# Attention head sums moved to TensorE as transposes added in PSUM, with a feature-major result and new engine lists

**Trace summary.** The page is one execution under the profiler, slowest core; times in us unless marked ns, Lnnn a source line. Parts: engine busy times, 40 slices in busy tenths (PEclk is TensorE's granted clock), DMA queues, the critical chain, the costliest instruction groups (busy, mean ns, idle before and its releaser), DMA issues.

```text
span 123.2 us, 2015 instructions; the slowest of 8 cores (120.1 to 123.2 us)
## 1 busy us (share of the span) xinstructions
PE 96.3 (78%) x706; PEld 88.8 (72%) x706; DVE 83.0 (67%) x162; ACT 67.3 (55%) x181; POOL 67.2 (55%) x90
## 2 busy tenths in 40 slices
PE   5966299789608937964778989799999999999900
PEld 5942276769508936953667879799999999999900
DVE  0072299969999999979998997879945972100110
ACT  1225307997077216516689788688577533644320
POOL 4044069989996891587447658446643614521020
PEclk9999959999975699999999999999999999999995
DMA  1669971000000000000000000000000100100101
GB/s 62 121 146 320 274 264 72 6 0 0 0 0 3 0 3 0 5 0 3 0 0 0 0 5 0 0 0 0 5 0 0 43 5 5 43 0 0 48 0 48
DMA packets 3452, 4.56 MB, mean 37 GB/s; under 512 B 368, under 2 KB 2160, under 8 KB 3440
## 3 DMA queue, kind: packets, MB, share of 16 engines
q1 hardware_dynamic: 2864, 3.88, 10.4%
q10 hardware_dynamic: 576, 0.52, 1.8%
HBM read 3.88 MB, written 0.52 MB: 36 GB/s over the span
## 4 chain that ended last, share of the span: by engine, by line
PE 32%; DVE 10%; ACT 3%; POOL 3%; issue 3%; POOLq 1%; DVEq 0%; ACTq 0%
PE ffn_ps L965 7%; PE ffn_ps L963 7%; PE misc_ps L985 6%; PE qkv_ps L965 4%; PE qkv_ps L963 4%; DVE xn L774 2%; DVE attn_ps L729 2%; PE ffn_ps L939 2%; PE qkv_ps L939 1%; ACT attn_sq L574 1%; POOL arg_mid L404 1%; DVE gate_act L794 1%; POOL rstd_mid L410 1%; DVE gate_act L787 1%; PE misc_ps L845 1%
## 5 line engine op out<-in xcount | busy, mean ns | idle before, releaser
L841 PE MATMUL ffn_ps<-ident 128*128 128x128 f32 x138 | 20.3, 300 | 2.2 <-POOL ident L373 1.5
L841 PEld LDWEIGHTS ffn_ps<-ident 128*128 128x128 f32 x138 | 19.1, 214 | 3.1 <-POOL ident L373 1.5
L302 POOL TENSOR_TENSOR kv_prods<-qkv_sb 128x1024 f32<-128x1024 f32 x4 | 11.4, 2847 | 3.9 <-DVE qkv_sb L695 3.9
L610 ACT ACTIVATE h_act<-ffn_ps,columns_sb 128x256 f32<-128x256 f32 x21 | 9.9, 473 | 6.1 <-PE ffn_ps L965 6.0
L963 PE MATMUL ffn_ps<-gate_act_hi,h_hi 128*128 128x256 f32 x44 | 11.8, 295 | 0.0
L884 PE MATMUL attn_ps<-w_prods,ident 128*128 128x128 f32 x48 | 8.0, 321 | 4.5 <-DVE attn_u L743 4.5
L334 POOL TENSOR_TENSOR gate_act_lo<-gate_act,gate_act_hi 128x256 fp32r<-128x256 f32 x10 | 7.5, 754 | 7.0 <-ACT gate_act_hi L598 3.8
L334 POOL TENSOR_TENSOR h_act_lo<-h_act,h_act_hi 128x256 fp32r<-128x256 f32 x11 | 8.1, 741 | 5.8 <-DVE h_act_hi L799 4.1
L884 PEld LDWEIGHTS attn_ps<-w_prods,ident 128*128 128x128 f32 x48 | 7.4, 234 | 5.3 <-DVE attn_u L743 4.7
L965 PE MATMUL ffn_ps<-gate_act_lo,h_hi 128*128 128x256 f32 x44 | 11.2, 283 | 0.0
L963 PE MATMUL ffn_ps<-h_act_hi,h_hi 128*128 128x256 f32 x40 | 10.2, 284 | 0.0
(11 more groups left out here) (128 smaller groups left out, 303.3 us busy)
## 6 DMA issues: line engine op xcount, KB each, us to landing
h_full<-in_h_t SPq DMA_DIRECT2D x2, 1024.0 KB, 15.9
xs<-in_x ACTq DMA_DIRECT2D x4, 128.0 KB, 7.9
f_full<-in_f_t SPq DMA_DIRECT2D x1, 512.0 KB, 14.1
out<-x SPq DMA_DIRECT2D x4, 128.0 KB, 1.8
w_sb<-in_w SPq DMA_DIRECT2D x1, 320.0 KB, 12.0
wqk_sb<-in_wqk SPq DMA_DIRECT2D x1, 256.0 KB, 4.1
rows_sb<-in_rows SPq DMA_DIRECT2D x1, 134.0 KB, 8.8
columns_sb<-in_columns SPq DMA_DIRECT2D x1, 8.5 KB, 5.1
```

The lines of the kernel that those rows point to most:

```text
L302: compute.tensor_tensor(kv_prods[:, t % KV_RING, :].rearrange("p (e d h) -> p e d h", d=HD, e=HD), k_ap, v_ap, ALU.mult).then_inc(kv_prods ...
L610: nc.scalar.activation(act_full[name][:, p % 2, j, :], ffn_bank(name, p, j), ACT.Gelu, scale=scale[:, j:j + 1]).then_inc(full_ready[name], 1)
L841: nc.tensor.matmul(ffn_ps[:, FFN_BANKS - 1, 0:PT], ident[:, :], ident[:, :], start=True, stop=True)
```

**Timings so far.**

| | before |
|---|---|
| median of 3 runs | 124.14 us (lowest 123.48) |
| span of the profiled core | 123.2 us (the cores: 120.1 to 123.2) |
| TensorE matmuls | 96.3 us busy, 78% of the span, 706 instructions |
| VectorE | 83.0 us, 67%, 162 instructions |
| ScalarE | 67.3 us, 55%, 181 instructions |
| GpSimd | 67.2 us, 55%, 90 instructions |

**Reference program.**

```python
x = x + layernorm(attn(layernorm(x)))
x = x + layernorm(ffn(layernorm(x)))

def attn(x):                      # E = 128, H = 16 heads of HD = 8, SCALE = 1/8
    xn = rms(x, g1)
    Q, K, V = (einsum('bsf,ef->bse', xn, W).reshape(b, s, H, HD) for W in (Wq, Wk, Wv))
    Q1, Q2 = split(elu(Q), 2, axis=-1);  K1, K2 = split(elu(K), 2, axis=-1)
    kv1 = einsum('bshe,bshd->bsed', K1, V) * SCALE      # summed over the heads of one token
    kv2 = einsum('bshe,bshd->bsed', K2, V) * SCALE
    w = einsum('bshe,bsed->bshd', Q1, kv1) - lmb * einsum('bshe,bsed->bshd', Q2, kv2)
    w = (1 - 0.2) * rms(w, g2)    # over the 8 features of a head
    w = rms(w, g3) + w            # over the 128 features of a token
    return einsum('bsf,ef->bse', gelu(einsum('bse,fe->bsf', w, W1)), W2) + w

def ffn(x):                       # 128 -> 512 -> 512 -> 512 -> 128, ternary weights
    h = silu(lin(x, w1)) * lin(x, w2)
    h = gelu(lin(h, h1));  h = gelu(lin(h, h2))
    return lin(h, w3)
```

**Patch.** The attention is rewritten. `x` is normalised ahead of its transpose (`scale_in`), so the projections need no later scaling, and the weights are only reordered, not multiplied with a centring matrix. The sums over heads are TensorE transposes of eight 128x128 blocks of a product that are added in one PSUM bank (`added_transposes`); for `kv` a copy and a small matmul with a folding matrix, which holds `SCALE` and minus lambda, bring it back with tokens on partitions. VectorE reads V and `kv` from PSUM, GpSimd from copies made by ScalarE. The transposed sum is the attention's result with features on partitions: the root mean squares become matmuls with matrices of ones, with logarithm and exponential on ScalarE over 128x256 elements, and the result is used as it is by the MLP. All eight PSUM banks are one pool with a fixed list of uses. The fp32r weights are made by DMA in place of ScalarE and VectorE. The input loads are reordered, the 138 instructions that `keep_clock` makes become 78, the last pair is finished tile by tile with ScalarE's root, and all engine lists are new: the feed-forward net runs for pairs 0 and 1 and then for pairs 2 and 3, two pairs interleaved, some sums cut in parts.

```diff
--- before.py
+++ after.py
...
+    KV_PRODUCTS_ON_POOL = (1, 3, 5, 7)
+    W_PRODUCTS_ON_POOL = (3, 5, 7)
...
+    IDLE_MATMULS = {
+        ("x_t", 0): 14, ("qk", 0): 3, ("qk", 1): 4, ("kv_t", 0): 1, ("attn", 0): 2, ("token", 2): 5,
+        ("token", 3): 2, ("xn2_t", 0): 4, ("f1", 0, 0): 4,
+    }
...
         def take_kv_products(engine, compute, t):
...
             engine.wait_ge(elu_ready, p + 1)
-            if t >= KV_RING:
...
-            k_ap = qkv_sb[:, t, E:QK].rearrange("p (e h) -> p e h", h=H)[:, :, None, :].broadcast_to([PT, HD, HD, H])
-            v_ap = qkv_sb[:, t, QK:].rearrange("p (d h) -> p d h", h=H)[:, None, :, :].broadcast_to([PT, HD, HD, H])
...
-                                  k_ap, v_ap, ALU.mult).then_inc(kv_prods_ready[t], 1)
+            engine.wait_ge(v_ps, p + 1)
+            if t in KV_PRODUCTS_ON_POOL:
+                wait_v_copy(engine, t)
+                v = v_sb[:, t, :]
+            else:
+                for other in tiles(p):
+                    wait_v_copy(engine, other)
+                v = tile_of(bank("v", p), t)
+            k_ap = qk_sb[:, t, E:QK].rearrange("p (h e) -> p h e", h=H)[:, :, :, None].broadcast_to([PT, H, HD, HD])
+            v_ap = v.rearrange("p (h d) -> p h d", h=H)[:, :, None, :].broadcast_to([PT, H, HD, HD])
+            compute.tensor_tensor(prods[:, t, :].rearrange("p (h e d) -> p h e d", d=HD, e=HD), k_ap, v_ap, ALU.mult
+                                  ).then_inc(kv_prods_by_pool if t in KV_PRODUCTS_ON_POOL else kv_prods_by_dve, 1)
...
+        def take_copy_kv_t(engine, copy, p):
+            engine.wait_ge(kv_t_ps, PAIR * (p + 1))
+            copy(kv_t[:, columns_of(p)], bank("kv_t", p)[:, 0:PTOK]).then_inc(kv_t_ready[p], 1)
+        def kv_of(t):
+            return bank("kv", t // PAIR)[:, (t % PAIR) * KV:(t % PAIR + 1) * KV]
...
         def take_w_products(engine, compute, t):
...
-            engine.wait_ge(kv_ready, t + 1)
...
-                engine.wait_ge(attn_ready, t - W_RING + 1)
-            q_ap = qkv_sb[:, t, 0:E].rearrange("p (e h) -> p e h", e=HD)[:, :, :, None].broadcast_to([PT, HD, H, HD])
-            kv_ap = kv_sb[:, t, :].rearrange("p (e d) -> p e d", d=HD)[:, :, None, :].broadcast_to([PT, HD, H, HD])
...
+            if t in W_PRODUCTS_ON_POOL:
+                wait_kv_copy(engine, t)
+                kv = kv_sb[:, t, :]
+            else:
+                for other in tiles(p):
+                    wait_kv_copy(engine, other)
+                kv = kv_of(t)
+            q_ap = qk_sb[:, t, 0:E].rearrange("p (e h) -> p e h", e=HD)[:, :, :, None].broadcast_to([PT, HD, H, HD])
+            kv_ap = kv.rearrange("p (e d) -> p e d", d=HD)[:, :, None, :].broadcast_to([PT, HD, H, HD])
+            compute.tensor_tensor(prods[:, t, :].rearrange("p (e h d) -> p e h d", e=HD, h=H), q_ap, kv_ap, ALU.mult
+                                  ).then_inc(w_prods_by_pool if t in W_PRODUCTS_ON_POOL else w_prods_by_dve, 1)
+        def take_token_squares(engine, compute, p):
+            engine.wait_ge(attn_2_ready, p + 1)
+            at = columns_of(p)
+            compute.tensor_tensor(root_t[:, at], attn_2t[:, at], attn_2t[:, at], ALU.mult
+                                  ).then_inc(token_squares_ready[p], 1)
+        def take_token_gain(engine, compute, p):
+            engine.wait_ge(token_rstd_ready, p + 1)
+            engine.wait_ge(gain_columns_ready, 2)
+            at = columns_of(p)
+            compute.tensor_scalar(root_t[:, at], root_t[:, at], token_gain_col[:, 0:1], 1.0, ALU.mult, ALU.add
+                                  ).then_inc(token_gain_ready[p], 1)
+        def take_tokens(engine, compute, p):
+            engine.wait_ge(token_gain_ready[p], 1)
+            at = columns_of(p)
+            compute.tensor_tensor(attn_3t[:, at], attn_2t[:, at], root_t[:, at], ALU.mult
+                                  ).then_inc(attn_3t_ready[p], 1)
...
-            sp.dma_start(wqk1_sb[:, :], wqk1).then_inc(wqk1_loaded, 16)
-            sp.dma_start(columns_sb[:, :], columns).then_inc(columns_loaded, 16)
+            sp.dma_start(xs[:, pair(0), :], x_v[:, pair(0), :]).then_inc(x_loaded[0], 16)
+            sp.dma_start(wqkv, wqk1[:, 0:3 * E]).then_inc(wqkv_loaded, 16)
             sp.dma_start(rows_sb[:, :], rows.partition_broadcast(PT)).then_inc(rows_loaded, 16)
+            sp.dma_start(xs[:, pair(3), :], x_v[:, pair(3), :]).then_inc(x_loaded[3], 16)
             sp.dma_start(w23_sb[:, :, :], w23.rearrange("(k p) o -> p k o", p=PT)).then_inc(w23_loaded, 16)
+            sp.dma_start(w1, wqk1[:, 3 * E:4 * E]).then_inc(w1_loaded, 16)
             sp.dma_start(w_full["f12"][:, :], w_dram["f12"]).then_inc(w_loaded["f12"], 16)
             for n in names[1:]:
                 sp.dma_start(w_full[n][:, :].rearrange("p (k o) -> p k o", k=NC), w_dram[n]).then_inc(w_loaded[n], 16)
-            for p in range(PAIRS):
+            for n in names:
+                sp.wait_ge(w_loaded[n], 16)
+                sp.dma_start(w_hi[n][:, :].bitcast(f32), w_full[n][:, :]).then_inc(w_hi_ready[n], 16)
...
+            def v_copy(t):
+                act.wait_ge(v_ps, t // PAIR + 1)
+                copy(v_sb[:, t, :], tile_of(bank("v", t // PAIR), t)).then_inc(v_copied, 1)
+            def copy_kv_t(p):
+                take_copy_kv_t(act, copy, p)
+            def kv_copy(t):
+                act.wait_ge(kv_ps, t // PAIR + 1)
+                copy(kv_sb[:, t, :], kv_of(t)).then_inc(kv_copied, 1)
...
+            def head_ln(p):
...
+                    act.wait_ge(small_ready, 4)
+                act.wait_ge(head_ps, p + 1)
+                nc.scalar.activation(root_t[:, columns_of(p)], bank("head", p)[:, 0:PTOK], ACT.Ln, bias=eps_col[:, 0:1]
+                                     ).then_inc(head_ln_ready, 1)
+            def head_exp(p):
                 act.wait_ge(head_ln_ready, p + 1)
-                nc.scalar.activation(head_rstd[:, pair(p), :], head_ln[:, pair(p), :], ACT.Exp, scale=-0.5
+                nc.scalar.activation(root_t[:, columns_of(p)], root_t[:, columns_of(p)], ACT.Exp, scale=-0.5
                                      ).then_inc(head_rstd_ready, 1)
...
+            def token_exp(p):
+                act.wait_ge(token_ln_ready, p + 1)
+                nc.scalar.activation(root_t[:, columns_of(p)], root_t[:, columns_of(p)], ACT.Exp, scale=-0.5
+                                     ).then_inc(token_rstd_ready, 1)
...
+            def last_rstd(t):
+                act.wait_ge(stats_ready["ffn"], PAIRS + t % PAIR)
+                nc.scalar.activation(ln_arg["ffn"][:, t:t + 1], ln_ss["ffn"][:, t:t + 1], ACT.Ln, scale=1.0 / E,
+                                     bias=ln_eps_col[:, 0:1]).then_inc(last_ln_ready, 1)
+                act.wait_ge(last_ln_ready, t % PAIR + 1)
+                nc.scalar.activation(ln_rstd["ffn"][:, t:t + 1], ln_arg["ffn"][:, t:t + 1], ACT.Exp, scale=-0.5
+                                     ).then_inc(last_rstd_ready, 1)
...
+            def scale_in(p):
+                dve.wait_ge(rstd_ready["in"], p + 1)
+                for t in tiles(p):
+                    last = nc.vector.tensor_scalar(xn[:, t, :], xs[:, t, :], in_stats[:, t, 0:1],
+                                                   ln_rstd["in"][:, t:t + 1], ALU.subtract, ALU.mult)
+                last.then_inc(x_scaled, 1)
...
             def elu(p):
...
-                                               ).then_inc(elu_ready, 1)
+                nc.vector.scalar_tensor_tensor(qk_sb[:, pair(p), :].rearrange("p t c -> p (t c)"), exp_part[:, p % 2, :],
+                                               -1.0, bank("qk", p), ALU.add, ALU.max).then_inc(elu_ready, 1)
...
-            def kv_sums(t):
-                dve.wait_ge(kv_prods_ready[t], 1)
-                sums = nc.vector.tensor_reduce(kv_sb[:, t, :], kv_prods[:, t % KV_RING, :].rearrange("p (g h) -> p g h", h=H),
-                                               X_AXIS, ALU.add)
-                if t not in W_SUMS_ON_DVE:
...
-            def w_sums(t):
...
-                dve.wait_ge(w_prods_ready[t], 1)
-                nc.vector.tensor_reduce(tile_of(attn_ps, t), w_prods[:, t % W_RING, :].rearrange("p (e g) -> p g e", e=HD),
-                                        X_AXIS, ALU.add).then_inc(attn_ready, 1)
...
+            def heads(p):
...
+                    dve.wait_ge(gain_columns_ready, 2)
+                dve.wait_ge(head_rstd_ready, p + 1)
+                nc.vector.scalar_tensor_tensor(attn_2t[:, columns_of(p)], bank("attn", p)[:, 0:PTOK], head_gain[:, 0:1],
+                                               root_t[:, columns_of(p)], ALU.mult, ALU.mult).then_inc(attn_2_ready, 1)
...
+            def last_final(t):
+                dve.wait_ge(last_rstd_ready, t % PAIR + 1)
+                add_normalised(t).then_inc(out_ready, 1)
...
-            kv_sums(1); elu(1); weights_high(0); w23_sum_of(); w_products(1); kv_products(2); kv_sums(2); elu(2)
```

(99 more changed lines are left out.)

846 lines of the change are left out of this document (388 added, 458 removed), and 23 rows, old and new, of tables (BANK_USES, FFN_USES).

**After the run.** Change in run time: -14.1%.

| | before | after |
|---|---|---|
| median of 4 runs | 124.02 us | 106.25 us (106.00 to 106.54) |
| ratio, 95% interval | | 0.8585 (0.8553 to 0.8617) |
| span of the profiled core | 123.2 us | 104.7 us (the cores: 102.7 to 104.7) |
| granted TensorE clock, mean, by core | 0.939 to 0.970 | 0.981 to 0.994 |

The change makes the kernel 14% faster, 17.8 us. One of the four runs of the kernel before took 500.9 us; it is an outlier that is left out of the ratio, and without it the median before is 123.90 us.

The account below looks back on a forecast made before the run. VectorE was taken to set the pace until pair 0's input to the feed-forward net is split, TensorE from there: 51 + 52 + 5.5 = 108.5 us, rounded to 109, with a range of 102 to 117 us.

Parts of the forecast that it names:

- First step: Start of the kernel: loading x first and dropping the weight product brings the first ELU 2 us forward.
- Second step: VectorE up to pair 0's split: about 25 us removed, additions and later work counted, net 12 us; split about 51, not 63.4.
- the loss to new waits: VectorE before the split: waits on ScalarE's logarithms, exponentials and table loads reduce the net 12 us; no size given.
- Third step: VectorE's list: a weight copy of 2.4 us is removed, counted within the about 25 us.
- Fourth step: TensorE behind the split: work stays about 50 us, the net itself unchanged; 52 us allowed with the new interleaving.
- Fifth step: End of the kernel, behind TensorE's work: 5.5 us allowed, where last normalisation and store took 6 us before.
- The way to the other side: Attention: longer round trips stall VectorE, fewer fillers halve TensorE's clock, split no earlier: 127 us; chance of slower 0.04.

**Why the prediction was right, and where it was off.**

Forecast were 109 us with a range of 102 to 117; it took 106.25 us, 124.02 before. The direction and the range held. The forecast was a sum of three terms: 51 us up to the "split" of pair 0 (VectorE's step that makes the low half of the first pair's input to the feed-forward net), then 52 us of TensorE up to its last matmul, then 5.5 us for the end. On the profiled core the three came out as 48.75, 49.45 and 6.5 us (104.7 - 98.2). They fill the span of 104.7 us. That execution took 106.54 us, and the 1.8 us outside the span had no term.

**The main cause.** Before, VectorE's list set the time up to the split: it was busy for 45.20 of the 47.67 us between the first ELU and the split, and is now for 29.03 of 37.63. In the medians of the cores this stretch went from 48.0 to 37.6 us, 10.4 of the 17.8 us gained: 14.3 us less of VectorE's busy time and 4.0 us more of its waits. Two parts of the change are shown to carry this. With the `kv` sums over heads put back on VectorE (and the old order in which the `kv` product is walked), the kernel took 117.24 us, 11.0 us more, and the stretch was 47.9 us, as long as in the kernel before. With VectorE's products reading V and `kv` from copies in SBUF in place of PSUM, it took 112.32 us, 6.1 us more, and the stretch was 43.9 us. The two add up to more than the 10.4 us; what else was changed in the stretch costs time as well as saves it (new waits, the normalisation of `x`, smaller steps on 128x256 elements), so the parts are not to be added. What the rest of the attention's new form is worth by itself (the `w` sums of tiles 6 and 7 on TensorE, the token residual gone, the result with features on partitions) was not tried.

**First step: the first ELU 2 us earlier, by loading `x` first and dropping the weight product.** It came 2.4 us earlier in the median of the cores. Of the two reasons given, the first falls: with the old load order the kernel took 106.32 us, and the ELU came 0.55 us later. The other 1.8 us or so belong to the rest of the way from `x` to the ELU, where the centring product of the weights is gone; that it is this alone was not tried.

**Second step: a net gain of 12 us up to the split, the 2 us included.** Measured: 2.4 + 10.4 = 12.8 us in the median of the cores. The size was right within 0.8 us, but the way to it missed a mechanism, so part of this is luck. The groups' durations were taken as work, and part of them was waiting of VectorE and GpSimd for each other. The token residual was counted with 6.0 us: in one place before the split two of its steps took 3.86 us together, in another two took 0.61. The first ELU took 0.68 us and another 2.80 us. That VectorE's products would fall from means of 1.59 and 1.76 us to 1.21 and 1.22 us with one operand in PSUM stood in no term of the sum, though the place of that operand is worth 6.1 us. That it is the place and not the order of the elements is shown by the run with the `kv` sums back on VectorE: it walks the elements in the old order and VectorE's `kv` products still take 1.22 us. GpSimd's `kv` products fell from a mean of 2.85 to 1.95 us for both reasons: in the old order they take 2.34 us undisturbed, in the new one 1.95. What hid the missing term is that the loss to new waits was named without a size, and it measured 6.1 us on the profiled core, 4.0 in the median of the cores.

The Trainium skill has the rule on its page "SBUF — State Buffer", section "Who interferes with whom": a VectorE instruction with both inputs in SBUF contends with a GpSimd instruction that reads SBUF, one with at most one SBUF input, outside the two-port modes, does not. The runs agree: all nine products with an operand in PSUM took 1.21 or 1.22 us. With both operands in SBUF (the run of 112.32 us, its profiled core), the four that were issued while an instruction of GpSimd was under way took 2.19 to 2.98 us. Four others were issued just ahead of a product of GpSimd; they took 1.22 or 1.23 us, and GpSimd's 2.98 to 3.00 in place of 1.95. The same section of the Trainium skill calls it an exclusive lock, in which the order of issue decides who blocks; the trace agrees, as the four that were late ended 1.07 to 1.09 us behind the instruction of GpSimd that was under way.

**Third step: the weight copy of 2.4 us leaves VectorE.** With the high halves made by VectorE and ScalarE again, the kernel took 106.77 us, 0.5 us more and not clear of noise; from the first ELU to the split it was 1.1 us longer. The cast itself took 0.68 us. In the kernel before it took 2.45 us on the profiled core, beside GpSimd's products, but 0.69 us on six of the eight cores. This term was mis-sized by 1.3 to 1.9 us.

**Fourth step: 52 us of TensorE behind the split.** This was off by the most, 2.55 us: from the split to the last matmul it was 49.45 us on the profiled core, 53.8 before (medians of the cores 49.4 and 53.7). The prediction took this stretch as TensorE's own and allowed for the new order of the net to save 1.8 us. With the old order back, the kernel took 108.22 us, 2.0 us more: 1.1 us ahead of the last matmul (50.5 us) and 0.8 behind it. The other 3.2 us had no term. Most of them are not TensorE's. In the kernel before, TensorE waited for the third pair's normalised input until 14.25 us behind the split, and VectorE, with its part of the attention of pairs 2 and 3, was busy for 12.9 of 14.2 us up to there. With the new attention and the old order of the net the same input came 11.7 us behind the split (VectorE busy for 9.7 of 11.7 us), 2.5 us sooner. For the remaining 0.7 us there is a candidate: a high and low matmul of the net together start every 0.240 us before and every 0.233 us after. Over the net's 160 such pairs that is 160 x 0.007 = 1.1 us, by an estimate; why it is so stays open. That the fillers at the head of the net cost this time is refuted: the kernel before without 16 of them took 125.02 us, not less than 124.06, and two of its cores kept the granted clock at 1.00 there and still had the same stretch.

**Fifth step: 5.5 us for the end.** From the last matmul to the end of the span it was 6.5 us on the profiled core, 6.0 before, so this term was off by 1.0 us there; in the medians of the cores it was 5.4 us, 6.1 before. From last matmul to last addition 1.0 us was gained (1.4 us, 2.4 before): the last pair is finished tile by tile, and tile 6 is done while TensorE works on tile 7. Behind the addition it is 4.1 us in the median, 3.7 before, and 5.15 on the profiled core. The last pair now leaves in two stores of 64 KB, which take 3.2 us each to land there, where one of 128 KB takes 1.9 in the other pairs. But the variants of the kernel after with the same two stores have medians of 3.6 to 4.0 us here, so that the stores cost time is not shown.

**The way to the other side.** The feared case was VectorE waiting for round trips and TensorE's clock at half with 60 fillers fewer, 127 us. The waits came. The clock did not fall: it was granted 1.00 from the first ELU to the split on every core, with TensorE busy for 33.74 of 37.63 us (34.48 of 47.67 before), 128 transposes among its instructions. When half of them were taken away, with the `kv` sums back on VectorE, it was granted 0.52 from 20 to 31 us and 0.56 from 43 to 52 us. The transposes are not only cheap in TensorE's list, they stand in for the fillers.

**What to carry to other kernels.**

Before counting an engine's durations as work that can be removed or moved, compare the same instruction at the same size in several places and on several cores: 0.68 and 2.80 us, or 0.61 and 3.86, say that it waits for something else, and a change of operand place may give that back without removing anything. When VectorE and GpSimd do the same elementwise work side by side, let VectorE's read one operand where TensorE has just left it, in PSUM, and copy only for GpSimd. Sums over a free axis of a product can go to TensorE as added transposes when it is idle, and they keep it busy in place of fillers. Before a stretch is put down to one engine, follow the chain through it: here TensorE looked like the limit from the split on, but for some 14 us more what it waited for came from the other engines, VectorE above all. For the same reason fillers taken out there bought nothing.

**What the runs showed of the hardware.**

- A `kv` product of 128x1024 elements takes 1.22 us on VectorE in either order of walking its elements; on GpSimd it takes 1.95 us with heads outermost and 2.34 us with heads innermost, when nothing disturbs them. With both reading SBUF, one that meets the other's takes up to 2.98 us on VectorE and 3.00 on GpSimd. This also holds for other steps of VectorE in SBUF: the two normalisations of `x` at 12.97 us took 2.17 us beside GpSimd's product and 0.60 us elsewhere, the square at 30.45 us took 1.85 and elsewhere 0.42.
- Eight 128x128 transposes of float32 added in one PSUM region take 0.87 or 0.88 us in the chain after where nothing holds them up (0.11 us each, at a granted clock of 1.00), against 1.21 us for VectorE's sum over the same 128x1024 product.
- Sixteen matmuls that nobody reads, ahead of the net of the kernel before, neither cost nor saved time: without them the granted clock fell to between 0.54 and 0.60 for some 3 us on six cores and stayed at 1.00 on two, and the stretch from the split to the last addition was 56.1 us with them, without them, and on those two cores.
- The step of a high and low matmul pair is 0.240 us in the kernel before and in its variant and 0.233 us in the kernel after and in its variants, also where both were run on one chip; it was not expected and is not explained.
